# A two-phase block kernel: its beginning by halves with tokens first, norm as (x - mean) * rstd, and one of two accumulating banks emptied by ScalarE

## What was changed

- Beginning: the first tokens, X(0,0), are loaded first, on ScalarE's queue, fc's second half comes on SyncE's queue, and the projection weights come after the token loads of batches 0 and 1. The ternary weights of fc are made as (w > s/2) - (w < -s/2) on VectorE (before: sign times (|w| > s/2), with |w| and the sign from ScalarE). The low-rank factor U and the projection weights are prepared in two halves, and the first four tiles wait only for the first half of fcT and U. A `warm` step of 30 matmuls on constants is added on TensorE.
- Norm: `xn = (x - mean) * rstd` in one instruction instead of `x * rstd + shift`; the two GpSimd operations that made `shift` are gone.
- Landing: ScalarE copies `acc[1]` to SBUF (`lifted`), and VectorE scales it there; VectorE scales `acc[0]` from PSUM as before. The result is stored in two halves of a group.
- All slots of the three parts are rewritten; of these only the first part's beginning is shown.

```diff
--- before.py
+++ after.py
@@ -34,208 +34,197 @@
...
     "first": {
-        -56.6: [("fetch", "A", 0, 0)],
-        -43.6: [("load", "A", 1, 1)],
-        -43.3: [("signs", "A", 0, 0)],
-        -35.3: [("stats", "A", 0, 0), ("factors", "A", 0, 0)],
-        -25.9: [("signs", "A", 0, 1)],
-        -24.9: [("load", "A", 0, 0)],
-        -24.3: [("weights", "A", 0, 0)],
-        -20.6: [("factors", "A", 0, 1)],
-        -16.3: [("norm", "A", 0, 0)],
-        -15.9: [("weights", "A", 0, 1)],
-        -12.6: [("signs", "A", 0, 2)],
-        -12.3: [("weights", "A", 0, 2)],
-        -11.6: [("weights", "A", 0, 3)],
-        -11.3: [("weights", "A", 0, 4)],
-        -9.3: [("turn", "A", 0, 0)],
-        -7.9: [("weights", "A", 0, 5)],
-        -6.6: [("fetch", "A", 0, 1)],
-        -5.6: [("weights", "A", 0, 6)],
-        -5.3: [("stats", "A", 0, 1)],
-        -4.3: [("weights", "A", 0, 7)],
-        -2.9: [("z", "A", 0, 0)],
-        -1.3: [("masks", "A", 0, 0)],
-        -0.9: [("norm", "A", 0, 1)],
-        -0.6: [("stats", "A", 1, 0)],
-        -0.3: [("weights", "A", 0, 8), ("weights", "A", 0, 9)],
-        0.7: [("weights", "A", 0, 10)],
-        1.4: [("load", "A", 1, 0)],
-        1.7: [("turn", "A", 0, 1)],
+        -38.3: [("stats", "A", 0, 0)],
+        -27.3: [("warm", "A", 0, 30)],
+        -24.3: [("fetch", "A", 0, 0)],
+        -21.9: [("signs", "A", 0, 0)],
+        -21.3: [("signs", "A", 0, 1)],
+        -19.9: [("norm", "A", 0, 0)],
+        -18.9: [("factors", "A", 0, 0)],
+        -17.6: [("load", "A", 0, 0)],
+        -17.3: [("signs", "A", 0, 2), ("load", "A", 0, 1)],
+        -13.3: [("weights", "A", 0, 0)],
+        -12.3: [("load", "A", 1, 1), ("weights", "A", 0, 1)],
+        -8.6: [("factors", "A", 0, 1)],
+        -8.3: [("turn", "A", 0, 0)],
+        -7.9: [("load", "A", 1, 0), ("factors", "A", 0, 2)],
+        -7.3: [("signs", "A", 0, 3), ("weights", "A", 0, 2), ("split", "A", 0, 0)],
+        -6.3: [("z", "A", 0, 0)],
+        -5.6: [("weights", "A", 0, 3), ("split", "A", 0, 1), ("weights", "A", 0, 4)],
+        -5.3: [("weights", "A", 0, 5)],
+        -4.9: [("masks", "A", 0, 0)],
+        -3.3: [("weights", "A", 0, 6)],
+        -1.9: [("weights", "A", 0, 7)],
+        -0.6: [("stats", "A", 0, 1)],
+        0.1: [("weights", "A", 0, 8)],
+        1.7: [("weights", "A", 0, 9), ("weights", "A", 0, 10)],
+        2.1: [("norm", "A", 0, 1)],
...
@@ -455,8 +443,8 @@
...
 
-        fc_abs, fc_sign = (X[3][0], X[4][0]), (X[3][1], X[4][1])
-        proj_abs, proj_signs = (flat(xn[1][:, :, :]), proj_mag[:, :]), (flat(hid[:, :, :]), proj_sign[:, :])
+        fc_below, spare = (X[3][0], X[3][1]), hid
...
@@ -497,12 +486,12 @@
...
 
-            if n < 4:
-                q, k = n // 2, n % 2
+            if n in (2, 5):
+                q = n // 3
+                return [u_nat[:, 4 * q + m, :] for m in range(4)], U[:, q * 512:(q + 1) * 512]
+            if n < 6:
+                q, k = n // 3, n % 3
                 return [fc_in[:, 4 * q + m, k * P:(k + 1) * P] for m in range(4)], fcT[:, k, q * 512:(q + 1) * 512]
-            if n < 6:
-                q = n - 4
-                return [u_nat[:, 4 * q + m, :] for m in range(4)], U[:, q * 512:(q + 1) * 512]
...
@@ -517,8 +506,8 @@
...
 
-        BLOCK_BANK = [0, 1, 2, 3, 6, 7, 6, 2, 3] + [6] * 5
-        UP_BLOCKS, DOWN_BLOCKS, ALL_BLOCKS = 6, 10, 14
+        BLOCK_BANK = [2, 3, 6] * 3 + [2] + [6] * 4
+        UP_BLOCKS, DOWN_BLOCKS, ALL_BLOCKS = (3, 6), 10, 14
...
@@ -572,31 +561,31 @@
...
                     if s.name == "fetch" and s.number == 0:
-                        fetch(sp, ("u", "v", "fast_b", "gate"))
+                        fetch(sp, ("fc1",))
+                    elif s.name == "fetch" and s.number == 1:
+                        fetch(sp, ("proj", "W1", "b1", "w2", "bc", "b2"))
                     elif s.name == "fetch":
-                        fetch(sp, ("proj", "W1", "b1", "w2", "bc", "b2"))
...
                         fetch(sp, ("Wc",))
-                    elif s.name == "load":
+                    elif s.name == "load" and (s.batch, s.half) != (0, 0):
...
                             sp.wait_ge(blocks_copied, ALL_BLOCKS)
-                        elif s.batch == 4:
-                            sp.wait_ge(signs_done, 2)
                         else:
-                            wait(sp, stored[s.batch % XN][s.half], 16 * (s.batch // XN))
+                            wait(sp, stored[s.batch % XN][s.half], 32 * (s.batch // XN))
...
                     elif s.name == "land" and s.kind == "D":
-                        wait(sp, added, 2 * (s.group + 1))
-                        sp.dma_start(out[s.batch].rearrange("(p c) d -> p c d", p=P)[
-                                         :, s.half * GC:(s.half + 1) * GC, :],
-                                     tokens(s)[:, :, :]).then_inc(stored[s.batch % XN][s.half], 16)
+                        for h in range(2):
+                            wait(sp, added, 2 * s.group + h + 1)
+                            sp.dma_start(out[s.batch].rearrange("(p c) d -> p c d", p=P)[
+                                             :, s.half * GC + 2 * h:s.half * GC + 2 * h + 2, :],
+                                         tokens(s)[:, 2 * h:2 * h + 2, :]).then_inc(stored[s.batch % XN][s.half], 16)
...
                 for h in range(2):
-                    wait(sp, stored[n][h], 16 * len(range(n, B, XN)))
+                    wait(sp, stored[n][h], 32 * len(range(n, B, XN)))
...
@@ -617,43 +606,46 @@
...
                             .then_inc(var_done, 1)
-                        nc.gpsimd.tensor_scalar(minus_mean[q % 2][:, :], moments[q % 2][:, :, 0],
-                                                -1.0, None, ALU.mult).then_inc(mean_done, 1)
-                        wait(pool, mean_done, q + 1)
...
                                                 exponent[:, :], ALU.pow).then_inc(rstd_done, 1)
-                        wait(pool, rstd_done, q + 1)
-                        nc.gpsimd.tensor_tensor(shift[q % 2][:, :], minus_mean[q % 2][:, :],
-                                                rstd[q % 2][:, :], ALU.mult).then_inc(shift_done, 1)
...
         def _(act):
-            fetch(act, ("fc1",))
+            act.dma_start(X[0][0][:, :, :], x[0].rearrange("(p c) d -> p c d", p=P)[:, 0:GC, :])\
+                .then_inc(x_loaded[0][0], 16)
+            fetch(act, ("u", "v", "fast_b", "gate"))
+            act.wait_ge(memset_done, 3)
+            nc.scalar.activation(idle_out[:, :], exponent[:, :], ACT.Abs).then_inc(idle_done, 1)
...
                 for s in steps:
-                    if s.name == "signs" and s.number < 2:
-                        n = s.number
-                        rows = fc_in[:, n * HT // 2:(n + 1) * HT // 2, :]
-                        act.wait_ge(loaded[f"fc{n}"], 16)
-                        nc.scalar.activation(fc_abs[n][:, :, :], rows, ACT.Abs)
-                        nc.scalar.activation(fc_sign[n][:, :, :], rows, ACT.Sign).then_inc(signs_read, 1)
-                    elif s.name == "signs":
+                    if s.name == "signs" and s.number == 1:
+                        act.wait_ge(loaded["fc1"], 16)
+                        for t in range(HT // 2, HT):
+                            last = nc.scalar.activation(spare[:, t - HT // 2, :], fc_in[:, t, :], ACT.Abs,
+                                                        accum_out=fc_sum[:, t:t + 1])
+                        last.then_inc(sums_done, 1)
+                    elif s.name == "signs" and s.number == 2:
...
                         for t in range(KT):
-                            nc.scalar.activation(proj_abs[t], proj_in[:, t, :], ACT.Abs,
-                                                 accum_out=proj_sum[:, t:t + 1])
-                            last = nc.scalar.activation(proj_signs[t], proj_in[:, t, :], ACT.Sign)
-                        last.then_inc(signs_read, 1)
+                            last = nc.scalar.activation(proj_mag[:, t, :], proj_in[:, t, :], ACT.Abs,
+                                                        accum_out=proj_sum[:, t:t + 1])
+                        last.then_inc(sums_done, 1)
+                    elif s.name == "signs" and s.number == 3:
+                        act.wait_ge(sums_done, 2)
+                        for t in range(KT):
+                            last = nc.scalar.activation(proj_in[:, t, :], proj_in[:, t, :], ACT.Sign)
+                        last.then_inc(proj_signed, 1)
...
                         act.wait_ge(loaded["gate"], 16)
-                        nc.scalar.activation(flat(vf[:, :, :]), bank[5][:, 0:KT * R], ACT.Copy,
+                        nc.scalar.activation(flat(vf[:, :, :]), bank[7][:, 0:KT * R], ACT.Copy,
...
@@ -685,6 +677,10 @@
...
                         nc.scalar.activation(sq[t % 2][:, :], r[t % 3][:, :], ACT.Square).then_inc(sq_done, 1)
+                    elif s.name == "land":
```

(194 more changed lines are left out.)

128 lines of the change are left out of this document (14 added, 114 removed), and 63 rows, old and new, of the table SLOTS.

## What the kernel has to compute

```python
def _bitlinear(x, w_latent):
    scale = clip(mean(abs(w_latent), axis=1, keepdims=True), 1e-05, None)
    tern = clip(round(w_latent / scale), -1.0, 1.0)
    return x @ (tern * scale).T

def ffn(x):                     # w_fc 1024x256, w_proj 256x1024, u 1024x16, v 16x256
    h = _bitlinear(x, w_fc) + gate * (x @ v.T @ fast_b.T @ u.T)
    r = maximum(h, 0.0)
    return _bitlinear(r * r, w_proj)

def attn(x):
    s = tanh(x @ W1.T + b1) @ w2.T + b2
    e = exp(s - max(s over tokens))
    ctx = cumsum(e * x, tokens) / cumsum(e, tokens)
    return tanh(concat(ctx, x) @ Wc.T + bc)

x = x + 0.5 * ffn(layernorm(x))
x = x + attn(layernorm(x))
x = x + 0.5 * ffn(layernorm(x))
```

## Baseline

| what | value |
|---|---|
| median of 3 runs | 817.21 us (817.04 to 817.44) |
| profiled execution: its time, and its span | 816.86 us, 815.1 us |
| TensorE matmul (PE) busy | 777.5 us, 95% |
| VectorE (DVE) busy | 654.0 us, 80% |
| ScalarE (ACT) busy | 561.5 us, 69% |
| GpSimd (POOL) busy | 101.5 us, 12% |
| PE busy from 0 to 20 us, 20 to 26 us, 26 to 34 us | 6.27, 5.58, 4.62 us |
| PE busy from 52 to 770 us | 705.79 of 718 us |
| PE busy from 792 to 816 us | 15.68 us |

### Its profile

One profiled execution on the slowest core, in us unless ns is written; L12 is line 12 of the kernel. 1 busy time (PEld: TensorE's weight loads), 2 busy tenths in 40 slices (PEclk: granted clock), 3 DMA queues, 4 the chain that ended last, 5 costly groups with the idle time before them and its releaser, 6 DMA issues.

```text
span 815.1 us, 13733 instructions
## 1 busy us (share of the span) xinstructions
PE 777.5 (95%) x4700; PEld 678.5 (83%) x4700; DVE 654.0 (80%) x1640; ACT 561.5 (69%) x1019; POOL 101.5 (12%) x201
## 2 busy tenths in 40 slices
PE   3899999999999999999999999999999999998996
PEld 2689888888898888988889888888888988887885
DVE  6667978985898859987699867998689898977754
ACT  6777746775777667775677757777587765747774
POOL 1102211110111101101012000211111011110100
PEclk9999999999999999999999999999999999999999
DMA  7210000000200002000010002000000000000001
GB/s 235 85 53 1 1 1 2 1 2 1 78 27 1 1 0 79 27 2 0 24 56 27 1 1 78 27 1 1 1 27 27 1 1 1 27 21 7 27 26 52
DMA packets 8612, 21.00 MB, mean 26 GB/s; under 512 B 2256, under 2 KB 3936, under 8 KB 8544
## 3 DMA queue, kind: packets, MB, share of 16 engines
q1 hardware_dynamic: 8016, 19.62, 6.9%
q10 hardware_dynamic: 528, 0.52, 0.2%
HBM read 11.75 MB, written 8.39 MB: 25 GB/s over the span
## 4 chain that ended last, share of the span: by engine, by line
PE 70%; DVE 15%; issue 5%; ACT 5%; POOL 2%; DMA 2%; SPq 1%; DVEq 0%; ACTq 0%; POOLq 0%
PE bank L1036 22%; PE bank L1021 21%; PE bank L1070 10%; PE bank L1025 5%; PE bank L1055 4%; PE bank L999 4%; DVE xn L831 3%; DVE r2l L849 2%; PE bank L1011 2%; DVE bn L817 2%; ACT r2h L685 2%; DMA X<-in_L_attn_x_dram 2%; DVE fc_in L950 2%; ACT sq L687 2%; DVE ffn L857 1%
## 5 line engine op out<-in xcount | busy, mean ns | idle before, releaser
L1036 PE MATMUL bank<-projT,r2h 128*128 128x256 f32 x1024 | 260.9, 288 | 5.8 <-DVE ffn L857 4.0
L1036 PE MATMUL bank<-projT,r2l 128*128 128x256 f32 x1024 | 257.0, 283 | 0.0
L678 ACT ACTIVATE r<-bank,fc_scale 128x512 f32<-128x512 f32 x256 | 176.3, 689 | 112.6 <-PE bank L1025 111.8
L849 DVE TENSOR_TENSOR r2l<-sq,r2h 128x512 fp32r<-128x512 f32 x256 | 174.0, 685 | 92.7 <-ACT sq L687 91.4
L1036 PEld LDWEIGHTS bank<-projT,r2h 128*128 128x128 f32 x1024 | 194.2, 190 | 23.3 <-DVE r2l L849 8.7
L1021 PE MATMUL bank<-xl,fcT 128*128 128x512 f32 x512 | 202.3, 395 | 0.0
L1021 PE MATMUL bank<-xh,fcT 128*128 128x512 f32 x512 | 202.1, 395 | 0.0
L1036 PEld LDWEIGHTS bank<-projT,r2l 128*128 128x128 f32 x1024 | 195.2, 191 | 7.1
L685 ACT ACTIVATE r2h<-r 128x512 fp32r<-128x512 f32 x256 | 160.6, 628 | 0.0
L687 ACT ACTIVATE sq<-r 128x512 f32<-128x512 f32 x256 | 160.3, 626 | 0.0
L1021 PEld LDWEIGHTS bank<-xl,fcT 128*128 128x128 f32 x512 | 97.0, 189 | 13.0
(11 more groups left out here) (119 smaller groups left out, 1011.6 us busy)
## 6 DMA issues: line engine op xcount, KB each, us to landing
X<-in_L_attn_x_dram SPq DMA_DIRECT2D x16, 512.0 KB, 5.7
out_dram<-X SPq DMA_DIRECT2D x16, 512.0 KB, 2.6
proj_in<-in_L_ffn_w_proj_dram SPq DMA_DIRECT2D x1, 1024.0 KB, 9.0
fc_in<-in_L_ffn_w_fc_dram ACTq DMA_DIRECT2D x1, 512.0 KB, 5.2
fc_in<-in_L_ffn_w_fc_dram SPq DMA_DIRECT2D x1, 512.0 KB, 4.7
X<-in_L_attn_Wc_dram SPq DMA_DIRECT2D x1, 512.0 KB, 3.8
W_in<-in_L_attn_W_dram SPq DMA_DIRECT2D x1, 256.0 KB, 9.1
b1b<-in_L_attn_b_dram SPq DMA_DIRECT2D x1, 128.0 KB, 8.4
```

The costliest lines, as they stand in the source:

```text
L678: nc.scalar.activation(r[t % 3][:, :], work[s.bank][:, :], ACT.Relu, scale=fc_scale[:, s.j:s.j + 1]).then_inc(relu_done, 1)
L849: nc.vector.tensor_tensor(r2l[t % R2][:, :], sq[t % 2][:, :], r2h[t % R2][:, :].bitcast(F32), ALU.subtract).then_inc(r2l_done, 1)
L1036: last = nc.tensor.matmul(acc[c // 2][:, (c % 2) * D:(c % 2 + 1) * D], half[t % R2][:, c * P:(c + 1) * P], projT[:, s.j, :], start=(s.j == ...
```

## Expected

The prediction took TensorE to bound the kernel and summed 817.2 - 2 (beginning) - 2 (landing) - 1 (norm) - 0.5 (store) to about 811.7 us, with an 80% range of 807.5 to 816.5 us.

## Measured

New time over old: 0.9919, so faster.

The changed kernel took 811.04 us in the median (808.59 to 811.10, 4 runs), against 817.12 us for the kernel before beside it: ratio 0.9919, 95% interval 0.9900 to 0.9938, or 6.1 us less. The forecast was 811.7 us. The profiled execution of after is the quickest one, 808.59 us.

What follows compares the result with a forecast made beforehand.

Steps and rivals of the forecast that it cites:

- Slots: nothing: Rewritten order of steps in the middle and last batches: the prediction's sum held no term for it.
- Norm form: 1 us: TensorE's 4.5 us wait for normalised tokens: without minus_mean and shift, about 1 us of it goes.
- Landing: 2 us gained: TensorE's 4.0 us wait for emptied banks: two banks emptied side by side save about half, 2 us.
- The way to a loss: ScalarE's copy delays next tiles 0.2 us in 32 groups, late projection weights eat the beginning's gain: 820 us; slower 0.11.
- Beginning: 2 us: Before the first U product: it comes near 26.5 us instead of 28.95, later blocks take one back; 1.5 to 2.5 us gained.
- Store in halves: 0.5 us: Last landing, two scalings and an addition: its order stays, but storing by halves may save 0.5 us.
- Every gain has to come out of 37.6 us of idle time.: Whole kernel: TensorE is busy 777.5 of 815.1 us, so gains can come only from its idle time.

Runs made afterwards that it cites:

- the landing undone: The changed kernel with both banks emptied and scaled by VectorE as before, without ScalarE's copy, all else kept: 806.29 us, ratio 0.9873.

## Afterwards

### Why the total was right and most of its terms were not

The change made the kernel 6.1 us faster (817.12 to 811.04 us), and the forecast was 5.5. The main cause of the measured gain is the part to which the forecast gave nothing, the rewritten order of the steps: with the new slot tables of the middle and the last batches alone, the kernel before went from 817.03 to 809.31 us. That the forecast came out right is luck: gains that it missed and a cost that it took for a gain cancelled. Measured one by one, the order of the steps gives 7.7 us, the norm form 2.3, the copy of the landing takes 3.7 in the new order, and the new beginning with the store in halves gives nothing that can be measured: 6.3 us together.

- *Slots: nothing.* Missed by 7.7 us (ratio 0.9905, 0.9889 to 0.9922). The tables made up most of the diff, and the forecast left them out of its sum. In the last fifth of the kernel (from 643 us to the last landing) they took TensorE's waits from 7.2 to 3.8 us, those for the softmax's running total (1.8 us) and for the tokens' low parts, xl (0.9 us), to none. Some 3.7 us came in the batches before. There 0.55 us is a matter of where the mark falls, and about 2.5 us lie in pauses of TensorE behind token transposes, mostly too short to be listed as waits; which moved step removed them is open.
- *Norm form: 1 us.* Right in kind, too small: alone it gave 2.3 us (817.03 to 814.77 us, ratio 0.9974). TensorE's wait for the normalised tokens, xn, fell from 4.5 to 2.7 us in the profiled execution. Together with the slots it gave 10.7 us, so the two add up within their intervals.
- *Landing: 2 us gained.* Wrong in sign. Put alone into the kernel before, ScalarE's copy cost 2.0 us (ratio 1.0022, 1.0013 to 1.0031); taken out of the changed kernel it gave back 3.7 us (810.01 to 806.29 us). The failed step was that two banks emptied side by side halve the wait for them. TensorE waits for the first bank, which VectorE empties in the same 0.68 us as ever: 4.0 us of waits before and 3.8 after, at the same nine places, and each of the nine stands ahead of the first product into the first bank. None was for the second. What the copy adds is a wait of VectorE for ScalarE, 5.5 us in nine places of the changed kernel and 3.9 us in seven when put alone into the kernel before; in all but the last of them the copy stands behind a tanh. VectorE's scaling is not saved, as it is done on the copy. In one batch followed through, 0.59 us of VectorE's waiting became 0.36 us of waiting on TensorE, and the kernel with the copy fell 0.45 us further behind the one without; three more batches show the same pair of waits.
- *The way to a loss: a copy at each group's end in front of relu and square holds back the next tiles, and late projection weights eat the gain of the beginning.* The forecast had the place right but not the engine: TensorE waited 0.2 us for relu in the whole changed kernel, and the queue behind VectorE's second scaling paid. The Trainium skill, in "TensorE: Matmul & The Clock Gate", section "Architectural detail: the array is 16× 32×32, not 1× 128×128", calls ScalarE and VectorE strict first-in first-out; the trace agrees: nothing behind the scaling moved ahead of it in those 0.59 us. The late weights were there too: in the 808.59 us execution the chain of the beginning starts with their transfer, 12.0 us long and landed at 16.2 us, and on ScalarE their absolute values stand in front of the copies of fcT.
- *Beginning: 2 us.* The forecast found 2.5 us at the first product with the low-rank factor U, gave 1 back, and put in 2. That product was forecast at 26.5 us and stood at 28.95 before; it came at 26.98 us in one execution, at 29.38 in another, and at 28.29 with the landing undone. The first 34 us held 17.5 of the 37.6 us of idle time, the largest part but not most of it. For the end the new beginning is worth nothing that can be measured: slots and norm form without it gave a ratio of 0.9869 (0.9854 to 0.9884), with it and the store in halves 0.9873 (0.9859 to 0.9886). After the first group of tokens the kernel with the new beginning was 1.2 us ahead of the one without, after the second 0.8 us behind, and at the 29th of 32 level with it. The first part's later slots were rewritten as well, and no run has them apart from the beginning.
- *Why the time scatters.* fast_b, v and gate queue behind the first tokens on ScalarE's queue. In one execution of the changed kernel the small matmuls on them began at 12.86 us, in another at 17.27 us, and ScalarE came to the absolute values of the projection weights at 16.19 and 18.76 us. The two took 808.59 and 811.16 us. Part of this distance is the clock: executions whose mean granted clock was 0.995 took about 810.0 us, and those at 0.989 to 0.991 took 811.0 to 811.3; with the landing undone and fast_b just as late, the clock was full again 6.1 us earlier and the first U product came 1.1 us earlier. That the late transfers make up the rest is an argument from these traces, not an experiment: the run that moved fast_b and v ahead left gate behind, and took 810.89 us.
- *Store in halves: 0.5 us.* Seen in the span, mostly not in the time. From the start of the last landing to the end of the span it is 5.4 us with halves and 5.9 us without (804.0 - 798.57 and 804.4 - 798.54). But a launch took 2.0 to 2.2 us more than its span in every execution with the new beginning and the halves, and 1.7 to 1.8 us in every one without, so 0.1 to 0.2 us are left. No run has the halves alone.
- *"Every gain has to come out of 37.6 us of idle time."* Too strict. With the new slots alone TensorE's busy time fell from 777.5 to 773.8 us at the same 4700 matmuls: ends are modelled, and a short pause between matmuls passes for busy time.

### What to carry to other kernels

Before an operation is moved to an idle engine to free a bank sooner, look which bank the waiting engine asks for first, and which engine will wait for the helper: a helper that works in order, behind steps that depend on the engine it helps, makes that engine wait (here 2 to 4 us lost on a move that saved no work). When most lines of a diff reorder steps, that order is a term of the sum with its own price, and marks that recur in both traces, one per group, show in which stretch it pays. A forecast that comes true as a sum is worth no more than its terms: here the kernel with slots and norm form only, at 805.8 us, beats the whole change by some 4 us.

### What the runs showed of the hardware

A burst of 60 matmul passes from 1.2 to 9.8 us did not keep TensorE fast for the work at 17 us. It paused for 3.1 us, worked for 1.6 us, and the granted clock of the changed kernel fell to its lower level at 14.8 us, at the start of a second pause of 2.5 us. From 16 to 25 us it was 0.50 (1.2 of 2.4 GHz):

```profile
0.00:16.00 16.00, 10.14 (x72) 0.96 0.89 290
16.00:25.00 9.00, 6.85 (x27) 0.50 0.37 92
```

(The columns are stretch, length, busy time and count of TensorE's matmuls, granted clock, share of the DMA engines, GB/s.) Eight transposes took 1.9 us in there and 1.09 us at full clock. The clock was back at 25.0 us in this execution, at 27.2 us in a second one of the same kernel, and at 21.1 us with the landing undone.

For the kernel without the burst the view shows a clock of 1.00 all along, and its first transposes took 1.97 us all the same. The trace explains it: its first clock event, a rise to the full clock, is at 22.6 us, and a stretch ahead of the first event is shown as 1.00 without any record. So take the clock of a kernel's first microseconds from durations. Where there are events, the durations follow them: in the burst one pass took 0.42 us until 4.4 us and 0.275 us from 4.6 us on, and the first event is a rise at 4.5 us. The Trainium skill ("TensorE: Matmul & The Clock Gate", section "Seeing it yourself") warns that the clock's events in a trace have been observed to be unreliable; in these kernels' beginnings no event contradicts the durations.
